# Thirty-two messages in flight instead of sixteen, in three of six gather-and-add passes of a graph network on one core

## The chip, the core and the metric

The kernel runs on one core of one Trainium2 chip. Its time is device microseconds of one execution, start to end. The engines named below work side by side, each from an instruction stream of its own: TensorE (PE) multiplies matrices, its weight loads have rows of their own (PEld), VectorE (DVE) and ScalarE (ACT) do elementwise work, GpSimd (POOL) issues the indirect DMAs, SyncE (SP) issues plain DMAs. Each waits for the others by semaphores alone.

## What is computed

Four graph-network blocks on 6250 nodes with 128 features and 106250 edges sorted by destination, with a layer norm after each. The parts that matter here have one pattern, a sum over the edges that arrive at a node:

```python
# block 0 and the two sage layers
msg = x[src]                                            # a row of the table for each edge
s = jax.ops.segment_sum(msg, dst, num_segments=n)       # summed by destination
# block 3
h = jnp.einsum('nd,rdo->rno', x, W)                     # a table for each of 8 relations
msg = h[edge_type, src] * edge_weight[:, None]
out = out + jax.ops.segment_sum(msg, dst, num_segments=num_nodes)
```

The attention layer (`gat`) and the relational layer (`rgcn`) between them are such sums too, with weights for each edge. Block 2 runs an edge network over the edges in order of their source.

## The kernel before

The edges stand in 832 tiles of 128 (`T` = 832). One function, `aggregate`, does a whole pass over them. It is called six times, for `block0`, `sage1`, `sage2`, `gat`, `rgcn` and `block3`; a seventh pass of the same shape, the edge network, has 880 tiles and code of its own (L1988).

For tile t, a pass does four things, on three engines:

- POOL gathers the 128 source rows by an indirect DMA into one of `U` = 16 message buffers (L374). Its 832 gathers are written out one after the other, not in a loop. From the 17th on, each waits until the tile that used the same buffer before is done (`tile_done`, L373).
- DVE makes the tile's one-hot matrix (L388, or L385 where edges have weights): it says which row of a window of 128 nodes each edge belongs to. There are 16 places for one-hots, and DVE makes them eight tiles (`HU`) ahead of its adds.
- PE multiplies message by one-hot into one of 8 PSUM windows (L556) and raises `tile_done`. Ahead of each pair of tiles it waits until DVE has added what stood in the two windows before (`window_used`), then for the one-hot (`hot_ready`), and for the gather (`gathered[u]`).
- DVE adds the window to the accumulator in SBUF at a place that it reads from the table of bases (L476). The bases of eight tiles are loaded into registers at once (L291).

PE and DVE run this as a hardware loop of `ITERS` = 52 turns of 16 tiles (L575 and L509). DVE's order within a turn is: one-hot of tile u+8, wait for tile u (for the second of its pair), add of tile u. `sage1` and `block3` have rows of 128 floats, `sage2` of 256, and so two windows to a tile. At the start of `sage1` and `sage2` DVE clears the accumulator (L453); `block3` starts from one already filled.

Between two passes stand other stages, on the nodes (weights, norms, tables that the next pass gathers from), and POOL's scatter of records, also by indirect DMAs. The scatter stage of block 2 (L2122 to L2241) is the one that runs hardware loops on all engines and no gathers.

Of the kernel before, what the change touches and what calls it, by code (L numbers as in the profile page):

```python
# [26 lines left out]
P = 128  # L27
NODES, EDGES = 6250, 106250
C = 128
# [7 lines left out]
TAIL = NODES - (NT - 1) * P  # L37
U = 16
HU = U // 2
# [26 lines left out]
assert EW * P >= T * P and EDGES // EW >= 16  # L66
assert NT == NG * GN and EB * P >= T + HU and NODES + P <= ACCW and NT <= ITERS
assert T * P - EDGES < 2 * P
# [241 lines left out]

def aggregate(nc, m, phase, table, index, weights, blocks, clear=True, degree=False, clears_tables=False, places_edges=False, own=False, fuses=None, loads=(), records=None, bias=None):

# [3 lines left out]

    e = m.edge
    heads = max(1, len(weights))
    row = heads * blocks * P
    outs = 2 if degree else blocks  # L320
    n = e.passes
    e.passes += 1
    hots0, e.hots = e.hots, e.hots + (T + HU) * heads
    turns0, done0, used0 = n * ITERS, n * T, n * T + HU
    with ExitStack() as ctx:
        sb, pb, sem = place(nc, ctx, phase)
        message = [sb(f"message{u}", [P, row]) for u in range(U)]
        hot = sb("hot", [P, U, heads * P])
        banks = [pb(f"windows{k}", [P, 2, outs, P]) for k in range(HU // 2)]
        ps = [banks[k // 2][:, k % 2] for k in range(HU)]  # L330
        inside = pb("inside", [P, 1024])[:, 0:T] if places_edges else None
# [36 lines left out]
        @block.gpsimd  # L368
        def _(pool):
            for it in range(ITERS):  # L370
                for u in range(U):
                    if it > 0:
                        pool.wait_ge(e.tile_done, done0 + (it - 1) * U + u + 1)  # L373
                    pool.indirect_dma_start(message[u][:], None, table,  # L374
                                            bass.IndirectOffsetOnAxis(ap=index[:, it * U + u:it * U + u + 1], axis=0)).then_inc(e.gathered[u], 16)
            if records and not places_edges:
                pool.wait_ge(weights_in, 16 * len(loads))
                records.write_early(pool)

        @block.vector  # L380
        def _(dve):
# [62 lines left out]
            if places_edges:  # L444
# [4 lines left out]
                nc.vector.tensor_copy(position[:, T - 1:T], dump[:, 1:2]).then_inc(placed, 1)  # L449
            if turns0 == 0:  # L450
                nc.vector.memset(m.norm[:], 0.0).then_inc(e.window_used, HU)
            if clear:
                nc.vector.memset(m.acc[:, 0:outs, :], 0.0).then_inc(cleared, 1)  # L453
                dve.wait_ge(cleared, 1)
            for u in range(HU):
                one_hot(slice(u, u + 1), u)
            def turn(it, nodes_too, part=None, n=None, blocks_placed=0, first_block=0, bias=None):
                for u in range(U):
# [9 lines left out]
                    if part == "place" and u in (6, 14)[:blocks_placed]:  # L468
                        dve.wait_ge(ranked, first_block + n * blocks_placed + u // HU + 1)
                    one_hot(bass.ds(it * U + u + HU, 1), (u + HU) % U)  # L470
                    dve.wait_ge(e.tile_done, done0 + it * U + (u | 1) + 1)
                    dve.wait_ge(e.window_used, used0 + it * U + u)
                    window = m.acc[:, 0:outs, bass.ds(base[k], P)]
                    if nodes_too and own and u == 10:
                        dve.wait_ge(own_used, it + 1)
                    nc.vector.tensor_tensor(window, window, ps[k], ALU.add).then_inc(e.window_used, 1)  # L476
                    if nodes_too and own and u == 2:
# [25 lines left out]
            elif own or fuses:  # L503
                with dve.Fori(0, NT, 1) as it:
                    turn(it, True)
                with dve.Fori(NT, ITERS, 1) as it:
                    turn(it, False)
            else:
                with dve.Fori(0, ITERS, 1) as it:  # L509
                    turn(it, False)  # L510
# [6 lines left out]
        def _(pe):  # L517
# [22 lines left out]
            def turn(it, nodes_too, starts=False):  # L540
                for u in range(U):
                    k = u % HU
                    if u % 2 == 0:
                        pe.wait_ge(e.window_used, used0 + it * U + u + 2 - HU)
                    if starts and u == HU:
# [5 lines left out]
                    pe.wait_ge(e.hot_ready, hots0 + (it * U + u + 1) * heads)  # L551
                    pe.wait_ge(e.gathered[u], 16 * (turns0 + it + 1))
                    for b in range(blocks):
# [20 lines left out]
            else:  # L574
                with pe.Fori(0, ITERS, 1) as it:  # L575
                    turn(it, False)
# [1963 lines left out]
class EdgeSemaphores:  # L2540

    def __init__(self, sem):
        self.passes, self.hots = 0, 0
        self.gathered = [sem(f"gathered{u}") for u in range(U)]
        self.hot_ready, self.tile_done, self.window_used = sem("hot_ready", "tile_done", "window_used")


def gnn_blocks(nc, a):
    with ExitStack() as ctx:
# [36 lines left out]
        with nc.cleanup_on_exit(), ExitStack() as scope:  # L2586
# [9 lines left out]
            with ExitStack() as weights:  # L2596
                kept, _, _ = place(nc, weights, "weights")
                w, records = Sage1(kept, a), Records(m, kept, sem, "sage1")
                aggregate(nc, m, "sage1", m.t_x, m.src, [], 1, clears_tables=True, loads=[*w.loads, records.load], records=records)
                after_sage1(nc, m, a, w, records)  # L2600
            w, records = Sage2(scoped, a), Records(m, scoped, sem, "sage2")
            aggregate(nc, m, "sage2", m.t_s1, m.src, [], 2, loads=[*w.loads, records.load], records=records)
            after_sage2(nc, m, a, w, records)
# [22 lines left out]
        with ExitStack() as by_source:  # L2626
# [9 lines left out]
            with ExitStack() as scope:  # L2636
                scoped, _, _ = place(nc, scope, "third")
                m.acc = scoped("acc", [P, 1, ACCW])
                after_block2(nc, m, a, w)
                aggregate(nc, m, "block3", m.t_rel8.rearrange("n (r f) -> (n r) f", f=C), m.src8, [m.w_edge], 1, clear=False)  # L2640
                after_block3(nc, m, a)
# [21 lines left out]
```

## Time and profile before

| | us |
|---|---|
| time, median of 3 runs (9335.77 to 9339.21) | 9337.53 |
| span of the profiled execution | 11291.9 |
| POOL busy in the profiled execution | 6814.7 |
| PE busy | 5780.6 |
| DVE busy | 4723.1 |

The profile is of one execution, and that one took 1954.4 us longer than the timed ones. A sum over rows of the profile is a sum in its time; what stands in it but not in a timed run has to be told apart. In a row of a timeline the number in square brackets is how long the engine was idle before, and what ended that; "issue" means that the profile shows nothing that the engine waited for, "remote" that the releaser isn't shown. In a table of stretches the busy times (with counts) are followed by the granted clock of TensorE, the busy share of the DMA engines and GB/s.

### The profile page before, as it was taken

What the parts mean: (1) busy time and instruction counts of PE and PEld (TensorE: products, weight loads), DVE (VectorE), ACT (ScalarE), POOL (GpSimd) and SP (SyncE); (2) the same over time, 40 slices, a digit from 0 to 9 for tenths busy, and PEclk for the clock granted to TensorE, in tenths of its full rate; (3) what the DMA queues carried; (4) which work ended last, traced back from release to release, by engine and by line L of the source; (5) the groups of instructions that cost most, each with busy time, mean ns of one, the idle gap of its engine ahead of it and who ended that gap; (6) DMA issues with size and microseconds to landing.
All of it is one profiled execution on the core that took longest, in us unless ns stands there. A gap on an engine that the chain in (4) does not pass through costs nothing. (4 is left out here: it accounts for less than half of the span.)

```text
span 11291.9 us, 135050 instructions
## 1 busy us (share of the span) xinstructions
PE 5780.6 (51%) x30105; PEld 4841.3 (43%) x30105; DVE 4723.1 (42%) x16306; ACT 1133.8 (10%) x2570; POOL 6814.7 (60%) x7484
## 2 busy tenths in 40 slices
PE   5555333334555544291777764344355556963333
PEld 4555323334554422161777733333244445833332
DVE  6666333333444401185666623333311213833334
ACT  0000000000000001180000000000122223820000
POOL 5666666665666654507666646666566665836665
PEclk6666555556666666555999975555666667975555
DMA  2111121112333311001666621111356655531111
GB/s 77 45 45 45 24 58 46 46 46 76 90 90 90 88 36 48 1 7 49 186 186 186 185 90 46 46 45 46 70 154 158 159 153 143 159 112 46 46 46 47
DMA packets 666146, 935.82 MB, mean 83 GB/s; under 512 B 276164, under 2 KB 445164, under 8 KB 665500
## 3 DMA queue, kind: packets, MB, share of 16 engines
q0 software_dynamic: 271328, 605.65, 20.2%
q1 hardware_dynamic: 295136, 324.43, 9.4%
q10 hardware_dynamic: 99548, 4.42, 0.7%
q14 instruction: 107, 0.88, 0.0%
q8 instruction: 27, 0.44, 0.0%
HBM read 790.93 MB, written 143.03 MB: 83 GB/s over the span
## 5 line engine op out<-in xcount | busy, mean ns | idle before, releaser
L556 PE MATMUL sage_windows<-sage_hot,sage_message 128*128 128x128 f32 x4992 | 1082.9, 394 | 1345.2 <-DVE sage_hot L388 595.5
L556 PE MATMUL block_windows<-block_hot,block_message 128*128 128x128 f32 x3328 | 943.1, 417 | 1292.2 <-DVE third_acc L476 429.6
L556 PEld LDWEIGHTS sage_windows<-sage_hot,sage_message 128*128 128x128 f32 x4992 | 972.9, 293 | 1455.5 <-issue 805.3
L556 PEld LDWEIGHTS block_windows<-block_hot,block_message 128*128 128x128 f32 x3328 | 762.0, 300 | 1419.7 <-issue 805.4
L1988 POOL DMA_INDIRECT eh_message<-t_q,all_position x880 | 833.2, 947 | 521.4 <-issue 243.4
L374 POOL DMA_INDIRECT block_message<-t_rel,all_src x832 | 790.2, 950 | 573.5 <-issue 210.4
L476 DVE TENSOR_TENSOR first_acc<-first_acc,sage_windows 128x128 f32 (+1 forms) x1664 | 590.9, 355 | 1179.0 <-remote 634.5
L374 POOL DMA_INDIRECT rgcn_message<-t_rel,all_src x832 | 789.6, 949 | 475.8 <-issue 204.0
L374 POOL DMA_INDIRECT gat_message<-t_h,all_src x832 | 790.3, 950 | 461.4 <-remote 202.8
L556 PE MATMUL gat_windows<-gat_hot,gat_message 128*128 128x128 f32 x6656 | 900.8, 292 | 327.9 <-issue 216.5
L374 POOL DMA_INDIRECT sage_message<-t_s,all_src x832 | 789.8, 949 | 460.4 <-issue 196.0
L374 POOL DMA_INDIRECT block_message<-in_x,all_src x832 | 790.4, 950 | 442.2 <-issue 210.8
L374 POOL DMA_INDIRECT sage_message<-t_x,all_src x832 | 788.2, 947 | 440.9 <-issue 209.5
L556 PEld LDWEIGHTS gat_windows<-gat_hot,gat_message 128*128 128x128 f32 x6656 | 848.8, 206 | 376.7 <-issue 373.1
L556 PE MATMUL rgcn_windows<-rgcn_hot,rgcn_message 128*128 128x128 f32 x1664 | 440.9, 435 | 577.1 <-DVE second_acc_rgcn L476 265.4
L2045 PE MATMUL eh_ps<-eh_hot,eh_window 128*128 128x128 f32 x1760 | 504.4, 382 | 387.6 <-issue 252.5
L2018 DVE TENSOR_SCALAR_CACHE_REDUCE eh_hot<-eh_low_rows,all_column 128x128 f32<-128x128 bf16 x880 | 243.8, 342 | 1082.9 <-DMA eh_low_rows<-t_low 870.0
L556 PEld LDWEIGHTS rgcn_windows<-rgcn_hot,rgcn_message 128*128 128x128 f32 x1664 | 374.6, 317 | 638.5 <-issue 469.5
L388 DVE TENSOR_SCALAR sage_hot<-all_iota,all_rel 128x128 f32<-128x128 f32 x1680 | 510.7, 306 | 314.3 <-issue 254.6
L590 POOL DMA_INDIRECT t_rec<-attention_records,all_position x347 | 364.1, 1049 | 456.5 <-POOLq L1145 345.6
L2045 PEld LDWEIGHTS eh_ps<-eh_hot,eh_window 128*128 128x128 f32 x1760 | 395.7, 277 | 469.1 <-issue 327.2
L385 DVE TENSOR_SCALAR gat_hot<-all_iota,all_rel,all_alpha 128x128 f32<-128x128 f32 x1680 | 513.4, 355 | 36.0 <-issue 34.2
(429 smaller groups left out, 10362.0 us busy)
## 6 DMA issues: line engine op xcount, KB each, us to landing
eh_window<-t_p SPq DMA_DIRECT2D x880, 64.0 KB
t_hidden<-eh_hidden SPq DMA_DIRECT2D x110, 512.0 KB
sc_rows<-t_hidden SPq DMA_DIRECT2D x110, 512.0 KB, 3.5
eh_low_rows<-t_low SPq DMA_DIRECT2D x110, 256.0 KB
t_rel<-n_h SPq DMA_DIRECT2D x49, 512.0 KB, 2.6
eh_message<-t_q,all_position POOLq DMA_INDIRECT x880
block_message<-in_x,all_src POOLq DMA_INDIRECT x832
sage_message<-t_x,all_src POOLq DMA_INDIRECT x832
```

The lines of the kernel that those rows point to most:

```text
L374: pool.indirect_dma_start(message[u][:], None, table, bass.IndirectOffsetOnAxis(ap=index[:, it * U + u:it * U + u + 1], axis=0)).then_inc( ...
L385: ins = nc.vector.tensor_scalar(hot[:, u, k * P:(k + 1) * P], m.iota[:], m.rel[:, t], weights[k][:, t], ALU.is_equal, ALU.mult)
L388: ins = nc.vector.tensor_scalar(hot[:, u, :], m.iota[:], m.rel[:, t], None, ALU.is_equal)
L476: nc.vector.tensor_tensor(window, window, ps[k], ALU.add).then_inc(e.window_used, 1)
L556: last = nc.tensor.matmul(ps[k][:, b, :], message[u][:, f:f + P], hot[:, u, j * P:(j + 1) * P], start=(j == 0), stop=(j == heads - 1))
L590: pool.indirect_dma_start(m.t_rec, bass.IndirectOffsetOnAxis(ap=m.position[:, t0 + n:t0 + n + 1], axis=0), records[:, n, :], None).then_in ...
L1988: pool.indirect_dma_start(message[:, u, :], None, m.t_q, bass.IndirectOffsetOnAxis(ap=m.dst[:, it * U + u:it * U + u + 1], axis=0)).then_i ...
L2018: nc.vector.tensor_scalar(hot[:, q, e], rows, m.column[:], 0.0, ALU.is_equal, ALU.add, accum_out=m.of_source[:, bass.ds(it * U + q * QU + ...
L2045: nc.tensor.matmul(ps[q][:, e], window[:, u, :], hot[:, q, e], start=False, stop=False, skip_group_check=True)
```

## The change

Three of the six calls, `sage1`, `sage2` and `block3`, get `deep=True`. In them U is 32 instead of 16: 32 message buffers, 32 one-hots, 16 PSUM windows in place of 8, each pair of them in a bank of its own (all eight banks), one-hots made 16 tiles ahead instead of 8, and a loop of 26 turns of 32 tiles. POOL's gathers stay 832, of the same rows in the same order; the first 32 of them wait for no buffer. Sixteen semaphores are added, one to a message buffer. The passes `block0`, `gat` and `rgcn` are as they were.

```diff
-U = 16
+SHALLOW, DEEP = 16, 32
+U = SHALLOW
...
     e = m.edge
+    U = DEEP if deep else SHALLOW
+    AHEAD_OF_ADDS, ROUNDS = U // 2, T // U
...
-    hots0, e.hots = e.hots, e.hots + (T + HU) * heads
-    turns0, done0, used0 = n * ITERS, n * T, n * T + HU
+    hots0, e.hots = e.hots, e.hots + (T + AHEAD_OF_ADDS) * heads
+    turns0, done0, used0 = tuple(e.turns[0:U]), n * T, n * T + HU
+    for u in range(U):
+        e.turns[u] += ROUNDS
...
-        banks = [pb(f"windows{k}", [P, 2, outs, P]) for k in range(HU // 2)]
-        ps = [banks[k // 2][:, k % 2] for k in range(HU)]
+        banks = [pb(f"windows{k}", [P, 2, 2 if deep else outs, P]) for k in range(AHEAD_OF_ADDS // 2)]
+        ps = [banks[k // 2][:, k % 2, 0:outs] for k in range(AHEAD_OF_ADDS)]
...
-            for it in range(ITERS):
+            for it in range(ROUNDS):
                 for u in range(U):
                     if it > 0:
                         pool.wait_ge(e.tile_done, done0 + (it - 1) * U + u + 1)
...
-            for u in range(HU):
+            for u in range(AHEAD_OF_ADDS):
                 one_hot(slice(u, u + 1), u)
...
-                    one_hot(bass.ds(it * U + u + HU, 1), (u + HU) % U)
+                    one_hot(bass.ds(it * U + u + AHEAD_OF_ADDS, 1), (u + AHEAD_OF_ADDS) % U)
...
-                    nc.vector.tensor_tensor(window, window, ps[k], ALU.add).then_inc(e.window_used, 1)
+                    nc.vector.tensor_tensor(window, window, ps[u % AHEAD_OF_ADDS], ALU.add).then_inc(e.window_used, 1)
...
-                with dve.Fori(0, ITERS, 1) as it:
+                with dve.Fori(0, ROUNDS, 1) as it:
                     turn(it, False)
...
-                    k = u % HU
+                    k = u % AHEAD_OF_ADDS
                     if u % 2 == 0:
-                        pe.wait_ge(e.window_used, used0 + it * U + u + 2 - HU)
+                        pe.wait_ge(e.window_used, used0 + it * U + u + 2 - AHEAD_OF_ADDS)
...
-                    pe.wait_ge(e.gathered[u], 16 * (turns0 + it + 1))
+                    pe.wait_ge(e.gathered[u], 16 * (turns0[u] + it + 1))
...
-                with pe.Fori(0, ITERS, 1) as it:
+                with pe.Fori(0, ROUNDS, 1) as it:
                     turn(it, False)
...
-        self.gathered = [sem(f"gathered{u}") for u in range(U)]
+        self.gathered = [sem(f"gathered{u}") for u in range(DEEP)]
...
-                aggregate(nc, m, "sage1", m.t_x, m.src, [], 1, clears_tables=True, loads=[*w.loads, records.load], records=records)
+                aggregate(nc, m, "sage1", m.t_x, m.src, [], 1, deep=True, clears_tables=True, loads=[*w.loads, records.load], records=records)
...
-            aggregate(nc, m, "sage2", m.t_s1, m.src, [], 2, loads=[*w.loads, records.load], records=records)
+            aggregate(nc, m, "sage2", m.t_s1, m.src, [], 2, deep=True, loads=[*w.loads, records.load], records=records)
...
-                aggregate(nc, m, "block3", m.t_rel8.rearrange("n (r f) -> (n r) f", f=C), m.src8, [m.w_edge], 1, clear=False)
+                aggregate(nc, m, "block3", m.t_rel8.rearrange("n (r f) -> (n r) f", f=C), m.src8, [m.w_edge], 1, deep=True, clear=False)
```

## Rows read from the trace of the kernel before

**Rows 1.** Cores: span of the profiled execution in us, mean granted TensorE clock.
```profile
core 0: 11291.9 us, clock 0.662
```
**Rows 2.** Stretches: sage1, sage2, scatter, block3; us, then busy PE, PEld, DVE, ACT, POOL.
```profile
1428.00:2629.00 1201.00, 432.68 (x1664) 364.22 (x1664) 418.89 (x1674) 0.00 (x0) 792.15 (x836) 0.54 0.18 47
...
2721.00:3944.00 1223.00, 650.22 (x3328) 608.64 (x3328) 507.32 (x1673) 0.00 (x0) 793.71 (x836) 0.69 0.32 91
...
9475.00:10034.00 559.00, 465.94 (x3085) 377.62 (x3084) 366.31 (x1408) 373.34 (x686) 299.71 (x660) 0.92 0.49 156
10034.00:11237.00 1203.00, 444.70 (x1664) 372.38 (x1664) 434.03 (x1671) 0.00 (x0) 790.21 (x832) 0.54 0.17 45
```
**Rows 3.** Groups by line, POOL: x count | busy, mean ns | idle before <- releasers.
```profile
L374 POOL DMA_INDIRECT block_message<-t_rel,all_src x832 | 790.2, 950 | 573.5 <-issue 210.4 <-ACTq L325 173.8 <-remote 118.3
L374 POOL DMA_INDIRECT sage_message<-t_s,all_src x832 | 789.8, 949 | 460.4 <-issue 196.0 <-remote 141.3 <-PE sage_windows L556 79.6
...
L374 POOL DMA_INDIRECT sage_message<-t_x,all_src x832 | 788.2, 947 | 440.9 <-issue 209.5 <-remote 130.1 <-PE sage_windows L556 62.9
...
L1421 POOL DMA_INDIRECT softmax_rows<-t_self,all_last_edge x49 | 46.4, 947 | 16.0 <-issue 14.6 <-DMA t_rec<-attention_records,all_position 1.4
```
**Rows 4.** Timeline of POOL between the stages, nothing else at work: start, us, what.
```profile
5233.26 0.95 POOL L1421 DMA_INDIRECT softmax_rows<-t_self,all_last_edge  x1 [0.30 <-issue]
```
**Rows 5.** Gathers of sage1, sage2 and block3: duration min/median/max, first and last start.
```profile
L374 POOL DMA_INDIRECT sage_message<-t_x,all_src x832: 942/947/1061, 1428.4 to 2618.2; - x167
L374 POOL DMA_INDIRECT sage_message<-t_s,all_src x832: 943/949/1066, 2721.2 to 3927.1; - x167
...
L374 POOL DMA_INDIRECT block_message<-t_rel,all_src x832: 942/947/1162, 10034.0 to 11223.0; - x167
```
**Rows 6.** Timeline of the start of block3.
```profile
10033.67 2.14 DVE L385 TENSOR_SCALAR block_hot<-all_iota,all_rel,all_w_edge 128x128 f32<-128x128 f32 x8
10034.04 1.16 POOL L374 DMA_INDIRECT block_message<-t_rel,all_src  x1 [173.81 <-ACTq L325]
...
10036.71 0.80 PE L556 MATMUL block_windows<-block_hot,block_message 128*128 128x128 f32 x2 [7.03 <-DMA block_message<-t_rel,all_src]
...
10039.14 0.29 DVE L476 TENSOR_TENSOR third_acc<-third_acc,block_windows 128x128 f32 x1 [3.33 <-PE block_windows L556]
```
**Rows 7.** Timeline within sage1, about the longest wait of its gathers.
```profile
1999.99 3.77 PE L556 MATMUL sage_windows<-sage_hot,sage_message 128*128 128x128 f32 x16 [0.80 <-DVE sage_hot L388]
...
2000.33 0.29 DVE L476 TENSOR_TENSOR first_acc<-first_acc,sage_windows 128x128 f32 x1
...
2000.76 0.29 DVE L476 TENSOR_TENSOR first_acc<-first_acc,sage_windows 128x128 f32 x1
...
2014.09 0.29 DVE L476 TENSOR_TENSOR first_acc<-first_acc,sage_windows 128x128 f32 x1 [2.52 <-issue]
...
2021.14 0.29 DVE L476 TENSOR_TENSOR first_acc<-first_acc,sage_windows 128x128 f32 x1 [1.17 <-remote]
2021.32 0.95 POOL L374 DMA_INDIRECT sage_message<-t_x,all_src  x1 [3.27 <-remote]
```
**Rows 8.** Busy time and count of sage1's multiplies and gathers from its start.
```profile
1428.00:2003.90 575.90, 206.27 (x800) 174.30 (x800) 382.59 (x404) 0.55 0.19 50
1428.00:2018.40 590.40, 208.68 (x808) 176.15 (x808) 393.36 (x415) 0.55 0.19 50
```
**Rows 9.** Waits of POOL by releaser, in sage1, sage2, block3: us, times, longest.
```profile
POOL sage_message L374 <- PE sage_windows L556: 62.9, 74, 3.0
...
POOL sage_message L374 <- PE sage_windows L556: 79.6, 64, 2.1
...
POOL block_message L374 <- PE block_windows L556: 71.0, 75, 3.5
```
**Rows 10.** Groups by line, PE at the first instructions of a new stretch of code.
```profile
L2339 PE MATMUL n_ps<-by_source_relation_w,by_source_summed 128*128 128x128 f32 x98 | 13.7, 297 | 9.2 <-PEq L2630 9.2
...
L886 PE MATMUL n_ps_t<-all_ident,all_x 128*128 128x128 f32 x49 | 8.8, 299 | 7.9 <-PEq L325 4.2 <-issue 3.7
```

More of the change, by code:

```diff
@@ L66 @@
 assert EW * P >= T * P and EDGES // EW >= 16
-assert NT == NG * GN and EB * P >= T + HU and NODES + P <= ACCW and NT <= ITERS
+assert T % DEEP == 0 and NT == NG * GN and EB * P >= T + DEEP // 2 and NODES + P <= ACCW and NT <= ITERS
 assert T * P - EDGES < 2 * P
@@ L308, in fill_records, with aggregate @@
     sp.wait_ge(written, 16)
-def aggregate(nc, m, phase, table, index, weights, blocks, clear=True, degree=False, clears_tables=False, places_edges=False, own=False, fuses=None, loads=(), records=None, bias=None):
+def aggregate(nc, m, phase, table, index, weights, blocks, deep=False, clear=True, degree=False, clears_tables=False, places_edges=False, own=False, fuses=None, loads=(), records=None, bias=None):
     e = m.edge
+    U = DEEP if deep else SHALLOW
+    AHEAD_OF_ADDS, ROUNDS = U // 2, T // U
     heads = max(1, len(weights))
@@ L449, in _ @@
                 nc.vector.tensor_copy(position[:, T - 1:T], dump[:, 1:2]).then_inc(placed, 1)
-            if turns0 == 0:
+            if done0 == 0:
                 nc.vector.memset(m.norm[:], 0.0).then_inc(e.window_used, HU)
@@ L2542, in __init__ @@
     def __init__(self, sem):
-        self.passes, self.hots = 0, 0
-        self.gathered = [sem(f"gathered{u}") for u in range(U)]
+        self.passes, self.hots, self.turns = 0, 0, [0] * DEEP
+        self.gathered = [sem(f"gathered{u}") for u in range(DEEP)]
         self.hot_ready, self.tile_done, self.window_used = sem("hot_ready", "tile_done", "window_used")
```

## The prediction

> **What bounds the kernel now.** The cores view comes first: the profiled execution spans 11291.9 us [rows 1], the median of the timed runs is 9337.5, so the profiled one has 1954.4 us that timed runs don't have. Whatever wait of the profile I want to take away, I must first ask whether a timed run has it.
>
> Next the table of stretches. In sage1, sage2 and block3 POOL is busy 790 to 794 us of 1201 to 1223, more than any other engine [rows 2]. The groups by line show what that is: 832 gathers of 0.95 us each in each pass [rows 3]. The same gather between two stages, where nothing else works, takes 0.95 us and comes 0.30 us after the one before, with no releaser but "issue" [rows 4]: POOL by itself starts a gather every 1.25 us, and 831 such steps are 1038.8 us. From first to last gather the three passes take 1189.8, 1205.9 and 1189.0 us [rows 5]. So POOL waits 151.0 + 167.1 + 150.2 = 468 us in them, and the rest is its own pace. Depth can touch these 468 us alone; the gathers stay 832 to a pass.
>
> Then the other side: how fast can PE and DVE take the tiles? At the start of block3, before anything is behind, the first gather starts at 10034.04, PE multiplies it at 10036.71 for 0.80 us, waiting for that DMA and nothing else, and DVE adds it at 10039.14, held by PE (it waits for both tiles of its pair) [rows 6]. A buffer is thus needed for 2.67 + 0.80 = 3.47 us, in which POOL starts 2.8 gathers. Three buffers would do in such a stretch; there are sixteen. When tiles stand ready, two adds of DVE start 0.43 us apart, and PE does 16 multiplies, two to a tile, in 3.77 us, 0.47 us a tile [rows 7]. In sage2 PE has four to a tile and is busy 650.22 us for 832 tiles, 0.78 us each [rows 2]. All are below 1.25.
>
> So why does POOL wait at all? The timeline within sage1 shows it. DVE's adds last 0.29 us throughout, but the one at 2014.09 comes after 2.52 us of "issue", in which the profile shows nothing waited for. The longest wait of POOL, 3.27 us, ends at 2021.32, and DVE gets going at 2021.14 [rows 7]. That gather is the 416th (415 are counted up to 2018.4 [rows 8]) and needs the buffer of the 400th tile. PE's 800 multiplies up to 2003.9 are 400 tiles [rows 8]: by the trace the tile was multiplied 17 us before. Sixteen buffers were not too few for the work; in stretches of some ten us everything crawls, instructions and signals alike. I take the crawl to be the profiled execution's own: if the other four passes wait like these three, all seven wait 7/3 x 468 = 1093 us (an estimate), and a timed run is shorter than the profiled one by more than that.
>
> **The change part by part.**
>
> - The gathers: 832 before and after, 0.95 + 0.30 us each [rows 4]. Change: 0. Sixteen more of them wait for no buffer at a pass's start; the 17th starts 16 x 1.25 = 20 us after the first, against 3.47 us until a tile is done in the clean start [rows 6], so it wouldn't have waited. Change: 0.
> - Buffers and windows, the point of the change: what they can bridge in a timed run is a hold-up of PE or DVE over 20 us, now 40. The price isn't shown by a profile that crawls. From above it is nothing gained; from below, all that POOL waits for PE by the profile's own releasers: 62.9 + 79.6 + 71.0 = 213.5 us in 213 waits [rows 9], less the 0.30 us that each gap has anyway, 150 us; at the far end all 468. I take 0, since the clean start is nearest to a run without a crawl.
> - One-hots made ahead: 16 in place of 8 before the first add. Eight take 2.14 us [rows 6], three passes 6.4 us. DVE makes them while the first gather is on its way, PE needs only the first one, and its first 16 tiles need no add now. What is queued behind them on DVE is the first add, which nobody waits for until the 17th tile, 20 us on. Cost 0; with that cover gone, 6.4.
> - The loops: 26 turns of 32, so 78 back jumps fewer in the three passes on each of PE and DVE, and twice the instructions between two. A turn has 32 x 1.25 = 40 us at POOL's pace, and PE's part is 32 x 0.47 = 15. A gain there is hidden; a loss is too, up to 25 us a jump. Not hidden is a stop after the last gather. The nearest rows are PE's first instructions in a new stretch of code, 4.2 and 9.2 us [rows 10]; both once in each of three passes are 40 us. I take 0.
> - The eight PSUM banks, the sixteen semaphores, the later count of `gathered`: PE writes the window that DVE isn't reading, as before. No instruction is added on POOL, SP or ACT, and no DMA moves past another. Change: 0.
>
> The sum is 0: 9337.5 us timed. In the profile's own time I expect 11291.9 less whatever part of the 468 us deeper buffers bridge while it crawls; a span that falls with a time that doesn't would be this theory's sign.
>
> A rule that speaks against the change: DVE's and PE's bodies double, and nothing in the rows shows a jump back that costs more than the gaps of rows 7. The Trainium skill, Runtime: NRT & Kernel Launch, section Instruction fetch mechanics, says that an engine streams instructions in blocks, keeps two of them, and that a taken branch to one no longer held must wait for a fetch. By the row, the turn's cost is 0 net; by the page, a body of twice the length is likelier to lie across blocks. In these passes the sum is 0 by both, as a jump has 25 us of cover; elsewhere it isn't, and that is the second rival.
>
> **The rivals.**
>
> *The waits are real and depth removes them (faster).* A timed run would crawl too, only less, and the profile names PE as POOL's releaser in 213 waits [rows 9]. If these go, the time is 9337.5 - 150 = 9188; if all 468 go, 8869. Against it: the tile of the longest wait had been multiplied 17 us earlier [rows 8], the clean start needs three buffers [rows 6], and the timed runs are shorter by more than the passes wait.
>
> *Later loops get dearer (slower).* The three bodies lengthen PE's and DVE's streams, and all code behind them moves. The place where that can hurt is block2's scatter, the stage of 559 us whose loops run on all engines with no gathers to set the pace; PE is busy 466 us of it [rows 2], so a stop of PE or DVE shows. Its loops on PE and DVE have 54 turns (L2241, L2203). If a body there comes to lie so that each jump back must fetch, at 4.2 us [rows 10] that is 227 us: 9565. It decides as soon as one such body crosses a limit that it didn't cross before; below that it costs nothing. For it: the code does move. Against it: nothing in the profile shows that a position matters. A move can take such a stop away too.
>
> **How the numbers follow.** Within 0.2% of the median is 9318.9 to 9356.2, about what a measurement of this kernel can tell from no change. No change has 0.76: pace and clean start speak for it, and it needs only that timed runs don't crawl as the profiled one did. Faster has 0.13, nearly all of it the first rival. Slower has 0.11: 0.07 the second rival, 0.04 the exposed one-hots and stops. The range goes from 9287, a third of the 150 us, to 9384, that is 9337.5 + 6.4 + 40. It leaves out about 0.09 below and 0.08 above.
>
> **What would show it.** Right: POOL's gathers keep 0.95 + 0.30 us; at the start of block3 PE still multiplies a tile about 2.7 us after its gather starts; the timed median stays within 19 us, even if the three passes shorten in the profile. Wrong: the time falls by more than 100 us and the three passes come near 1039 us from first to last gather, then timed runs did wait for buffers; or the scatter stage grows by over 50 us, then the code's place matters; or gathers last longer than 0.95 us with 32 buffers in use.

## The result, and the profile after

| | before | after |
|---|---|---|
| median of the timed runs, us | 9337.97 | 9357.17 |
| their range, us | 9333.59 to 9342.59 | 9355.52 to 9359.69 |
| span of the profiled execution, us | 11291.9 [rows 1] | 9354.0 |

The changed kernel is 19.2 us slower: a ratio of 1.0021, with a 95% interval of 1.0013 to 1.0029. It had been forecast as no change, 9337 us, with 9287 to 9384 as its range.

The profiled execution of the changed kernel is not stretched as the one of [rows 1] was. First the cores, then the gathers of the three changed passes (duration min/median/max, first and last start).

```profile
core 0: 9354.0 us, clock 0.650
```

```profile
L379 POOL DMA_INDIRECT sage_message<-t_x,all_src x832: 940/944/1071, 1235.0 to 2273.0; - x167
L379 POOL DMA_INDIRECT sage_message<-t_s,all_src x832: 942/946/1027, 2342.5 to 3381.8; - x167
...
L379 POOL DMA_INDIRECT rgcn_message<-t_rel,all_src x832: 940/944/1063, 5386.9 to 6424.5; - x167
L379 POOL DMA_INDIRECT block_message<-t_rel,all_src x832: 940/944/1160, 8252.6 to 9290.4; - x167
```

They answer to [rows 5]: 1038.0, 1039.3 and 1037.8 us from first to last gather, where the stretched profile of before had 1189.8, 1205.9 and 1189.0. That looks like the 468 us of waiting taken away. But rgcn, which still has sixteen buffers, takes 1037.6. The three changed passes and the unchanged rgcn alike go at GpSimd's own 1.25 us a gather.

The start of block3 answers to [rows 6], and the scatter stage to its row in [rows 2] (us; then busy PE, PEld, DVE, ACT, POOL).

```profile
8252.64 1.16 POOL L379 DMA_INDIRECT block_message<-t_rel,all_src  x1 [170.56 <-ACTq L330]
...
8255.84 0.80 PE L561 MATMUL block_windows<-block_hot,block_message 128*128 128x128 f32 x2 [7.57 <-DMA block_message<-t_rel,all_src]
```

```profile
7684.00:8252.00 568.00, 466.87 (x3099) 380.76 (x3099) 366.63 (x1405) 373.23 (x686) 307.59 (x660) 0.92 0.46 155
```

TensorE multiplies 3.20 us after the first gather starts (2.67 in [rows 6]) and waits for nothing but that DMA. In a pass nothing is lost and nothing gained. The scatter stage, in which no gather is changed, is 568 us against 559. Its VectorE rows show where: first the group of its one-hots, then two successive turns of its loop.

```profile
L2192 DVE TENSOR_TENSOR sc_hot<-all_iota,all_alpha 128x256 f32<-128x256 f32 x220 | 101.6, 462 | 18.6 <-issue 18.6
```

```profile
7904.21 0.43 DVE L2192 TENSOR_TENSOR sc_hot<-all_iota,all_alpha 128x256 f32<-128x256 f32 x1 [0.35 <-issue]
...
7910.56 0.43 DVE L2192 TENSOR_TENSOR sc_hot<-all_iota,all_alpha 128x256 f32<-128x256 f32 x1 [0.35 <-issue]
```

One turn is 6.35 us, and its first instruction after the jump back comes after 0.35 us in which nothing is waited for. The other place is the end of a changed pass. This is the end of sage1, then the first store of GpSimd after gat, an unchanged pass.

```profile
2278.12 0.97 POOL L620 DMA_INDIRECT t_rec<-weights_records_sage,all_position  x1 [0.30 <-issue]
...
2278.62 0.29 DVE L481 TENSOR_TENSOR first_acc<-first_acc,sage_windows 128x128 f32 x1
...
2287.44 1.94 PE L891 MATMUL n_ps_t<-all_ident,all_x 128*128 128x128 f32 x8 [9.57 <-PEq L330]
2287.44 1.93 DVE L912 TENSOR_TENSOR first_acc<-first_acc,all_inv_degree 128x512 f32<-128x512 f32 x3 [8.53 <-PEq L330]
2288.04 0.97 POOL L620 DMA_INDIRECT t_rec<-weights_records_sage,all_position  x1 [8.95 <-POOLq L330]
...
5277.85 0.97 POOL L620 DMA_INDIRECT t_rec<-second_records_gat,all_position  x1 [5.18 <-POOLq L330]
```

VectorE's last add is over at 2278.91, and all engines stand until GpSimd has left its block, the code of one pass (L330): its next store starts 8.95 us after the one of 2278.12 is over. In gat it is 5.18. What lasts there is GpSimd's drain, an instruction that stands at the end of its block; the trace records it, and no view lists it as work. The expectations below count to the end of the drain, 0.89 us less than such a row: 8.06 there is 8.95 here, and 4.30 is 5.19.

### The profile page after: what moved, and what is told of

It reads as the page before. It is cut to its first block and busy times, and to the rows that moved or that the text cites. A ratio compares the mean times of both kernels' runs of the same rounds, so it can differ in the third digit from the quotient of the medians.

```text
span 9354.0 us, 134528 instructions
## 1 busy us (share of the span) xinstructions
PE 6698.2 (72%) x30105; PEld 5051.5 (54%) x30105; DVE 4804.8 (51%) x16330; ACT 1137.3 (12%) x2570; POOL 6807.1 (73%) x7484
## 5 line engine op out<-in xcount | busy, mean ns | idle before, releaser
L561 PE MATMUL sage_windows<-sage_hot,sage_message 128*128 128x128 f32 x4992 | 1555.1, 448 | 637.5 <-DMA sage_message<-t_x,all_src 392.6
L561 PEld LDWEIGHTS sage_windows<-sage_hot,sage_message 128*128 128x128 f32 x4992 | 1133.4, 305 | 1059.2 <-issue 648.5
L561 PE MATMUL block_windows<-block_hot,block_message 128*128 128x128 f32 x3328 | 1243.8, 476 | 534.2 <-DMA block_message<-t_rel,all_src 404.2
L561 PEld LDWEIGHTS block_windows<-block_hot,block_message 128*128 128x128 f32 x3328 | 813.9, 304 | 955.8 <-issue 464.6
L561 PEld LDWEIGHTS gat_windows<-gat_hot,gat_message 128*128 128x128 f32 x6656 | 796.1, 191 | 306.9 <-DVE gat_hot L390 151.1
L561 PE MATMUL rgcn_windows<-rgcn_hot,rgcn_message 128*128 128x128 f32 x1664 | 630.7, 483 | 391.6 <-DMA rgcn_message<-t_rel,all_src 369.1
L2050 PE MATMUL eh_ps<-eh_hot,eh_window 128*128 128x128 f32 x1760 | 470.6, 360 | 409.3 <-DMA eh_message<-t_q,all_position 389.7
L561 PEld LDWEIGHTS rgcn_windows<-rgcn_hot,rgcn_message 128*128 128x128 f32 x1664 | 417.7, 312 | 599.1 <-DVE rgcn_hot L390 308.7
L2050 PEld LDWEIGHTS eh_ps<-eh_hot,eh_window 128*128 128x128 f32 x1760 | 367.5, 259 | 481.4 <-issue 467.3
L481 DVE TENSOR_TENSOR third_acc<-third_acc,block_windows 128x128 f32 x832 | 237.4, 285 | 523.0 <-PE block_windows L561 522.6
```

The costliest lines, as they stand in the source:

```text
L481: nc.vector.tensor_tensor(window, window, ps[u % AHEAD_OF_ADDS], ALU.add).then_inc(e.window_used, 1)
L561: last = nc.tensor.matmul(ps[k][:, b, :], message[u][:, f:f + P], hot[:, u, j * P:(j + 1) * P], start=(j == 0), stop=(j == heads - 1))
L2050: nc.tensor.matmul(ps[q][:, e], window[:, u, :], hot[:, q, e], start=False, stop=False, skip_group_check=True)
```

## The experiments

All totals are against the kernel before, timed on the same chip as the run in question. Of the two theories, one is for each place: theory 1 for the ends of the passes, theory 2 for the scatter loop.

**The kernel before, once more.** No edit.

> The kernel before, unchanged, for a second profile. The changed kernel is 19.2 us longer; its trace shows two places that could hold this: the end of each of the three changed passes, where GpSimd leaves its block 7.9 to 8.2 us after its last DMA (4.4 in the two unchanged passes gat and rgcn), and the 54 turns of the scatter stage, 6.35 us each against 6.19. Theory 1 (both places, 3 x 3.75 + 54 x 0.16 = 19.9 us): if this profile is not stretched as the first one was, its span is some 19 us under the changed kernel's 9354.0, the three passes end 4.4 us after GpSimd's last DMA, and the scatter turn is 6.19. Rival (the passes always ended late and the time is elsewhere): they end about 8 us after it here too. Ratio 1.000.

Measured: 9336.01 us, ratio 1.0000 (0.9991 to 1.0009). Its profile is not stretched this time. Cores, gathers of sage1 and block3, the end of sage1, and the group of the scatter one-hots:

```profile
core 0: 9346.5 us, clock 0.649
```

```profile
L374 POOL DMA_INDIRECT sage_message<-t_x,all_src x832: 940/945/1067, 1239.5 to 2278.7; - x167
...
L374 POOL DMA_INDIRECT block_message<-t_rel,all_src x832: 940/945/1162, 8246.7 to 9285.7; - x167
```

```profile
2283.83 0.97 POOL L615 DMA_INDIRECT t_rec<-weights_records_sage,all_position  x1 [0.31 <-issue]
...
2289.39 1.93 DVE L907 TENSOR_TENSOR first_acc<-first_acc,all_inv_degree 128x512 f32<-128x512 f32 x3 [5.11 <-PEq L325]
2289.99 0.97 POOL L615 DMA_INDIRECT t_rec<-weights_records_sage,all_position  x1 [5.19 <-POOLq L325]
```

```profile
L2187 DVE TENSOR_TENSOR sc_hot<-all_iota,all_alpha 128x256 f32<-128x256 f32 x220 | 101.8, 463 | 11.5 <-issue 11.4
```

With sixteen buffers the passes take 1039.2 and 1039.0 us: the waits of [rows 5] and [rows 9] were the stretched execution's own. Both places are found. The end of sage1 takes 5.19 us, 3.76 less than in the changed kernel; the scatter one-hots have 11.4 us of "issue" before them against 18.6, and the turn is 6.18 to 6.19 us, its jump back 0.21:

```profile
7902.64 0.43 DVE L2187 TENSOR_TENSOR sc_hot<-all_iota,all_alpha 128x256 f32<-128x256 f32 x1 [0.21 <-issue]
...
7908.82 0.43 DVE L2187 TENSOR_TENSOR sc_hot<-all_iota,all_alpha 128x256 f32<-128x256 f32 x1 [0.21 <-issue]
```

The span, 9346.5, is only 7.5 under the changed kernel's, not the 19 expected. The two profiled runs themselves were timed at 9348.35 and 9355.76, the first 12.3 us above the median of its kernel, the second 1.4 below, so the sum below is made from rows and set against medians.

**Semaphores without buffers.**

```diff
-        message = [sb(f"message{u}", [P, row]) for u in range(U)]
+        message = [sb(f"message{u}", [P, row]) for u in range(SHALLOW)]
...
-                    if it > 0:
-                        pool.wait_ge(e.tile_done, done0 + (it - 1) * U + u + 1)
-                    pool.indirect_dma_start(message[u][:], None, table,
+                    if it * U + u >= SHALLOW:
+                        pool.wait_ge(e.tile_done, done0 + it * U + u - SHALLOW + 1)
+                    pool.indirect_dma_start(message[u % SHALLOW][:], None, table,
```

> The changed kernel with 32 semaphores for the gathers and loop bodies of 32 tiles, but 16 message buffers, each gather waiting for the tile 16 before it. Theory 1a (GpSimd's late exit comes from the number of semaphores its gathers signal): the three passes still end about 8 us after the last DMA, total +19 us on the kernel before. Theory 1b (it comes from the buffers, 32 in flight): they end after 4.4 us, total +8.6 us (the scatter turns alone).

**Buffers without semaphores.** The changed kernel with the same wait for the tile 16 before, 32 buffers, and:

```diff
-                                            bass.IndirectOffsetOnAxis(ap=index[:, it * U + u:it * U + u + 1], axis=0)).then_inc(e.gathered[u], 16)
+                                            bass.IndirectOffsetOnAxis(ap=index[:, it * U + u:it * U + u + 1], axis=0)).then_inc(e.gathered[u % SHALLOW], 16)
...
-                    pe.wait_ge(e.gathered[u], 16 * (turns0[u] + it + 1))
+                    pe.wait_ge(e.gathered[u % SHALLOW], 16 * (turns0 + it * (U // SHALLOW) + u // SHALLOW + 1))
```

> The changed kernel with 32 message buffers and loop bodies of 32 tiles, but 16 semaphores for the gathers and at most 16 gathers ahead. Theory 1a (semaphores): the three passes end after 4.4 us, total +8.6 us on the kernel before. Theory 1b (buffers): they end after about 8 us, total +19 us. Both expect the scatter turn at 6.35.

Measured: with 32 semaphores and 16 buffers 9356.39 us, +20.5, ratio 1.0020 (1.0011 to 1.0029); with 16 semaphores and 32 buffers 9345.2 us, +9.3, ratio 1.0010 (1.0001 to 1.0019). The first store after GpSimd's exit from sage1, in the one and in the other:

```profile
2292.39 0.97 POOL L620 DMA_INDIRECT t_rec<-weights_records_sage,all_position  x1 [8.94 <-POOLq L330]
```

```profile
2282.94 0.96 POOL L618 DMA_INDIRECT t_rec<-weights_records_sage,all_position  x1 [5.19 <-POOLq L328]
```

The late exit follows the semaphores and not the buffers: theory 1b falls.

**VectorE's program moved, and nothing else.** A one-column memset each, into a tile that nobody reads:

```diff
+        pad = sb("pad", [P, 92]) if phase in ("gat", "rgcn") else None
...
+            for i in range(92 if pad is not None else 0):
+                nc.vector.memset(pad[:, i:i + 1], 0.0)
```

> The kernel before with 184 one-column memsets on VectorE (92 at the start of gat and of rgcn, beside the first gathers), so that VectorE's program reaches the scatter stage 184 instructions later, as in the changed kernel; passes as before. Theory 2 (the scatter turn is dearer because VectorE's loop lies elsewhere in its program): turn 6.35, total +8.6 us. Rival 2a (TensorE's longer program or something that the deep passes leave behind does it): turn 6.19, total 0.

Measured: 9344.11 us, +8.2, ratio 1.0009 (1.0000 to 1.0018). The turn of the scatter loop is 6.33 us, and

```profile
L2192 DVE TENSOR_TENSOR sc_hot<-all_iota,all_alpha 128x256 f32<-128x256 f32 x220 | 101.3, 461 | 18.0 <-issue 18.0
```

No deep pass is in this kernel. Where VectorE's loop lies in its program is enough to make it dearer; rival 2a falls.

**Other numbers of semaphores.**

```diff
+    S = {"sage1": 8, "block3": 64}.get(phase, U)
+    V = max(U, S)
...
-                    if it > 0:
-                        pool.wait_ge(e.tile_done, done0 + (it - 1) * U + u + 1)
+                    lag = min(S, U)
+                    if it * U + u >= lag:
+                        pool.wait_ge(e.tile_done, done0 + it * U + u - lag + 1)
...
-                                            bass.IndirectOffsetOnAxis(ap=index[:, it * U + u:it * U + u + 1], axis=0)).then_inc(e.gathered[u], 16)
+                                            bass.IndirectOffsetOnAxis(ap=index[:, it * U + u:it * U + u + 1], axis=0)).then_inc(gathered[(it * U + u) % S], 16)
```

> The kernel before with 8 semaphores for the gathers of sage1 (at most 8 ahead), 16 in sage2 as before, and 64 in block3 (16 buffers; TensorE's loop body has 64 tiles in 13 turns, VectorE's program is as before). Theory 1a, with a price for each semaphore: from 16 to 32 the end of GpSimd's block moved from 4.30 to 8.06 us after the last DMA where a store comes last, 0.235 us each, and with 32 it was 7.75 us behind the last gather. With 64 in block3 it would be 7.75 + 32 x 0.235 = 15.3 us behind the last gather against 4.7 to 5.0 with 16: total +10.5 us on the kernel before. In sage1 8 semaphores would take up to 1.9 us off the 4.30. Rival 1c (a step between 16 and 32, not a price for each): block3 ends 7.75 us after its last gather, total +2.9 us, and sage1 stays at 4.30. If sage1 waits for buffers with 8 ahead, its passes of 1.25 us a gather get longer; expected is no such wait, since a tile is done 3.4 to 4.1 us after its gather is issued, some 3 gathers.

Measured: 9343.62 us, +6.0, ratio 1.0006 (0.9997 to 1.0015). After sage1 with 8, and after sage2 with 16:

```profile
2290.28 0.96 POOL L622 DMA_INDIRECT t_rec<-weights_records_sage,all_position  x1 [8.62 <-POOLq L331]
...
3396.03 0.97 POOL L622 DMA_INDIRECT t_rec<-first_records_sage,all_position  x1 [5.19 <-POOLq L331]
```

Both versions fall. A price for each semaphore would have made 64 the latest, 15.3 us; its drain ended 6.76 us after the last gather. And 8 should have been earlier than 16; it was 3.43 us later. A step between 16 and 32 doesn't say that either. The total is the sum of the two ends: 3.43 in sage1, and 2.04 in block3, where VectorE's first instruction after the pass waited 2.46 us against 0.42 in the kernel before.

**The scatter loop put back, once in each kind of kernel.** The same memsets, 36 in gat and 36 in rgcn, added first to the changed kernel, then to the one with 32 buffers and 16 semaphores.

> The changed kernel with 72 one-column memsets on VectorE (36 in gat, 36 in rgcn), so that its scatter loop lies 184 + 72 = 256 instructions behind its place in the kernel before. Theory 2, with a price that repeats every 256 instructions: scatter turn back at 6.19, total +19.2 - 8.6 = +10.6 us on the kernel before. Rival 2b (the price does not repeat with 256, or goes by the distance from the program's start): turn 6.3 or more, total +19.

> Both causes undone, everything else of the change kept: 32 message buffers, 32 one-hots, sixteen partial sums in eight banks, 26 turns of 32 tiles, but 16 semaphores for the gathers, and 72 memsets that put VectorE's scatter loop 256 instructions behind its old place. Theories 1a and 2: total 0 +- 2 us against the kernel before; the gathers keep 1.25 us. If buffers, banks or longer loop bodies brought anything in the timed runs, the total would be negative here: the whole of it.

Measured: the first 9347.14 us, +9.6, ratio 1.0010 (1.0001 to 1.0019); the second 9338.77 us, +1.2, ratio 1.0001 (0.9992 to 1.0010). Rows of the first (the scatter one-hots, the store after sage1), then of the second (the same, and sage1's gathers):

```profile
L2197 DVE TENSOR_TENSOR sc_hot<-all_iota,all_alpha 128x256 f32<-128x256 f32 x220 | 101.7, 463 | 11.6 <-issue 11.4
```

```profile
2288.72 0.97 POOL L625 DMA_INDIRECT t_rec<-weights_records_sage,all_position  x1 [8.95 <-POOLq L330]
```

```profile
L2195 DVE TENSOR_TENSOR sc_hot<-all_iota,all_alpha 128x256 f32<-128x256 f32 x220 | 101.5, 462 | 11.5 <-issue 11.4
```

```profile
2286.03 0.96 POOL L623 DMA_INDIRECT t_rec<-weights_records_sage,all_position  x1 [5.19 <-POOLq L328]
```

```profile
L377 POOL DMA_INDIRECT sage_message<-t_x,all_src x832: 940/944/1062, 1236.4 to 2274.7; - x167
```

Each cause goes away by itself, and with both gone, the rest of the change (32 buffers, 32 one-hots, sixteen partial sums in eight banks, 26 turns of 32) is worth +1.2 us, which is no difference: the interval is 0.9 thousandths, some 8 us, to either side. Not in the second kernel is the depth itself, since its gathers wait for the tile 16 before. For that the passes speak: from first to last gather sage1 took 1038.0 us with 32 ahead and 1039.2 with 16.

**Fewer gathers ahead.**

```diff
+            lag = {"sage1": 8, "sage2": 4, "block3": 3}.get(phase, U)
...
-                    if it > 0:
-                        pool.wait_ge(e.tile_done, done0 + (it - 1) * U + u + 1)
+                    if it * U + u >= lag:
+                        pool.wait_ge(e.tile_done, done0 + it * U + u - lag + 1)
```

> The kernel before with fewer gathers ahead: a gather waits for the tile 8 before it in sage1, 4 before it in sage2, 3 before it in block3 (16 in all three before). The prediction's step 2 says that a buffer is needed again after 2.8 gathers; by the undisturbed traces a tile is done 3.4 to 4.1 us after its gather is issued. Theory: sage1 unchanged (8 x 1.25 = 10.0 us), sage2 unchanged or nearly (4 x 1.25 = 5.0), block3 slower: 3 x 1.25 = 3.75 us is short of about 3.9 plus the wait's own delay, so some 4.1 / 3 = 1.37 us a gather, 832 x 0.12 = +100 us. Rival (timed runs need many buffers, as the first profile's waits said): sage1 and sage2 get longer as well, by hundreds of us.

Measured: 9367.08 us, +29.5, ratio 1.0032 (1.0020 to 1.0045). Gathers of the three passes, then GpSimd's waits for TensorE in both sage passes (us, times, longest):

```profile
L375 POOL DMA_INDIRECT sage_message<-t_x,all_src x832: 940/944/1060, 1234.5 to 2273.8; - x167
L375 POOL DMA_INDIRECT sage_message<-t_s,all_src x832: 940/946/1003, 2339.9 to 3395.7; - x167
...
L375 POOL DMA_INDIRECT block_message<-t_rel,all_src x832: 938/944/1161, 8250.5 to 9301.8; - x167
```

```profile
POOL sage_message L375 <- PE sage_windows L557: 233.2, 708, 10.0
```

With 8 ahead sage1 takes 1039.3 us: nothing. With 4 ahead sage2 takes 1055.8, 14.8 more than the 1041.0 of the kernel before, and the longest wait, 10.0 us, is near its start. With 3 ahead block3 takes 1051.3, 12.3 more, not 100: a tile is mostly done within 3 x 1.25 us. The +100 expected there was wrong, and the rival, which wanted hundreds of us in sage1 and sage2, falls.

**What about the semaphores makes an exit late?**

```diff
+    kind, S = {'sage1': ('foreign', 16), 'sage2': ('round', 4), 'gat': ('round', 8), 'rgcn': ('round', 8), 'block3': ('round', 8), 'block0': ('round', 8)}.get(phase, ("round", U))
...
+        if kind == "round":
+            return e.gathered[t % S]
+        if kind == "foreign":
+            return e.gathered[U + t % U]
```

> The kernel before with other semaphores for the gathers, pass by pass; a gather waits for the tile as many before it as there are semaphores: block0, gat, rgcn and block3 8, sage1 16 that no pass had used before, sage2 4. The end of a pass, counted from the end of GpSimd's last DMA to the end of its drain, was 4.30 us with 16 semaphores (a store last) and 8.06 with 32, but 7.73 with 8 in sage1 and, with no store after the gathers, 4.7 to 5.0 with 16, 7.75 with 32, 6.76 with 64. Theory 3 (any number but 16 makes the end late, whatever the pass): 7.7 in gat and rgcn, 7.4 in block0 and block3, and sage1, with 16 new ones, 4.30. Rival 3a (late is what differs from the passes before, so semaphores whose use changes from pass to pass): gat, rgcn and block3 fall back to 4.3 to 5.0 once 8 is the rule, and sage1's new ones make it late. sage2 with 4 tells nothing that is predicted; its gathers wait some 16 us in all, as in the run with 4 ahead.

Measured: 9379.5 us, a single run beside 9342.1 for the kernel before; the late ends and the waits of 8 and 4 ahead are both in it. After sage1, sage2 and gat:

```profile
2295.10 0.97 POOL L636 DMA_INDIRECT t_rec<-weights_records_sage,all_position  x1 [5.19 <-POOLq L341]
...
3418.43 0.97 POOL L636 DMA_INDIRECT t_rec<-first_records_sage,all_position  x1 [6.33 <-POOLq L341]
...
5309.87 0.97 POOL L636 DMA_INDIRECT t_rec<-second_records_gat,all_position  x1 [8.62 <-POOLq L341]
```

The drains of gat and rgcn ended 7.73 us after the last DMA, those of block0 and block3 7.42, that of sage1 4.30, as theory 3 had it: it doesn't matter which pass it is or whether the semaphores were used before. Rival 3a falls. Four semaphores gave 5.45, between the two. With fewer semaphores these passes also had fewer gathers ahead, 8 or 4, and that is not the cause: in the run before this one, with 8 ahead in sage1 and 4 in sage2 but sixteen semaphores, both ends are at 4.30. The first store after its sage1:

```profile
2285.07 0.97 POOL L616 DMA_INDIRECT t_rec<-weights_records_sage,all_position  x1 [5.19 <-POOLq L325]
```

```diff
+        second = t // U >= ITERS // 2 if kind in ("first_half", "second_half") else t // U >= ITERS - 2
+        if kind == "first_half":
+            second = not second
+        return e.gathered[t % U + (U if second else 0)]
```

> The kernel before with 32 semaphores in three passes, but never more than 16 of them in turn: sage1 signals one sixteen in its first 416 gathers and the other in its last 416, sage2 the other way round, block3 changes to the second sixteen for its last 32 gathers. Theory 3b (what counts is the order of the last gathers, sixteen in turn): ends as with 16, 4.30 us after the last DMA in sage1 and sage2, 4.7 to 5.0 in block3. Rival 3c (each semaphore signalled anywhere in the pass counts): 8.06, 8.06 and 7.75, as with 32 in turn.

Measured: 9332.5 us, a single run beside 9342.1. After sage1:

```profile
2283.65 0.96 POOL L636 DMA_INDIRECT t_rec<-weights_records_sage,all_position  x1 [3.23 <-POOLq L341]
```

Neither: sage1 and sage2 ended 2.35 us after the last DMA, earlier than with one sixteen, and block3 at 4.68. The same 32 semaphores, each signalled 26 times, make an exit of 8.06 us in turn and of 2.35 in two halves. So it is neither how many there are nor how often each is signalled; the order of the signals decides. The last gathers alone don't, since one sixteen in turn all through ends at 4.30.

**Is the early exit worth having?** The same halves, in gat and rgcn as well, and not in block3.

> The kernel before with two sixteens of semaphores in sage1, sage2, gat and rgcn, one for the first 416 gathers of a pass and the other for the last 416 (in the run with such halves, sage1 and sage2 ended 2.35 us after GpSimd's last DMA instead of 4.30; all else as before). By the order of the last gathers' signals (theory 3d): four ends at 2.35 instead of 4.30, -7.8 us on the kernel before, about 9330. Rival 3e (the early ends there belonged to those two passes): gat and rgcn stay at 4.30, -3.9 us. At 0.08% the larger of the two is at the edge of what the timed runs tell.

Measured: 9333.53 us, -6.8, ratio 0.9991 (0.9982 to 1.0000). After sage1 and after gat:

```profile
2284.23 0.97 POOL L635 DMA_INDIRECT t_rec<-weights_records_sage,all_position  x1 [3.23 <-POOLq L341]
...
5268.95 0.96 POOL L635 DMA_INDIRECT t_rec<-second_records_gat,all_position  x1 [3.23 <-POOLq L341]
```

All four ends are 1.95 us shorter, so 7.8 us are expected and 6.8 measured; the interval just reaches no change. It is the largest gain of the versions timed more than once, and no more than a hint.

**Another place for the scatter loop.** The memsets again, 64 in gat and 64 in rgcn.

> The kernel before with 128 memsets on VectorE (64 in gat, 64 in rgcn): its scatter loop lies 128 instructions behind its old place, half of the 256 after which the old price came back. Theory 2 (the price of the jump back goes by the place): a turn between 6.1 and 6.35 us, between -4 and +9 us on the kernel before; if the price came back with 128 too, 6.19 and 0. Rival 2c (any place but the old one and its repeats is dear): 6.33 and +8.

Measured: 9340.13 us, -0.2, ratio 1.0000 (0.9991 to 1.0009).

```profile
L2192 DVE TENSOR_TENSOR sc_hot<-all_iota,all_alpha 128x256 f32<-128x256 f32 x220 | 101.7, 463 | 11.5 <-issue 11.4
```

The old price is back with 128 instructions as it was with 256 (the run with 72 memsets in the changed kernel); with 184 it is dear. Rival 2c falls.

**The sum.** From the rows: the ends cost 8.95 - 5.19 = 3.76 us in sage1, the same in sage2 (drains of 8.06 against 4.30), and in block3 2.67, where the trace has VectorE's first instruction after the pass waiting 3.09 us in the changed kernel and 0.42 in the kernel before:

```profile
9299.37 1.09 DVE L2425 TENSOR_TENSOR n_scaled<-third_acc,all_inv_degree 128x896 f32<-128x896 f32 x1 [3.09 <-PEq L330]
```

```profile
9291.93 1.09 DVE L2420 TENSOR_TENSOR n_scaled<-third_acc,all_inv_degree 128x896 f32<-128x896 f32 x1 [0.42 <-PEq L325]
```

The scatter one-hots take 349.0 us from first to last start in the changed kernel, 339.6 in the kernel before.

| kernel | ends | scatter | sum | measured |
|---|---|---|---|---|
| the change | 10.2 | 9.4 | 19.6 | 19.2 |
| semaphores without buffers | 10.5 | 7.9 | 18.4 | 20.5 |
| buffers without semaphores | 0 | about 8 | 8 | 9.3 |
| VectorE moved alone | 0 | 7.9 | 7.9 | 8.2 |
| the change, loop put back | 10.2 | 0.9 | 11.1 | 9.6 |
| both put back | 0 | 0 | 0 | 1.2 |

The measured differences have intervals of some 8 us to either side, so the total alone could not be split in two; the split is the rows'.

## Why the prediction missed, and where it held

*What bounds the passes: held.* GpSimd's 1.25 us a gather is the pace of the three passes in every profile that is not stretched, 1038 to 1041 us with 16, with 32, and in sage1 with 8 ahead.

*The crawl is the profiled execution's own: held, and now shown.* The same kernel before has a second profile with a span of 9346.5 us and no such waits. The rival that took them for real, and would have given 9188 or 8869, falls with it. The seven passes together, from first to last gather, are 1219 us longer in the first profile than in the second; the estimate was 1093.

*Three buffers would do: nearly.* Three ahead cost 12.3 us in block3, one part in 85 of the pass. What the step left out is the start of sage2, where four ahead wait 10 us at once.

*Buffers, windows, one-hots, gathers and longer loop bodies at 0: held together,* by the kernel with both causes put back, +1.2 us with 0.9 thousandths to either side. They were not tried one by one, and the 32 gathers ahead are not in that kernel; for them stand the passes, 1038.0 us against 1039.2 in sage1.

*"the sixteen semaphores ... No instruction is added on POOL ... Change: 0": the step that failed.* It looked for added instructions, and there are none; but GpSimd's exit from the block costs by the order in which its gathers signalled, 10.2 us in the three passes. The step before it came near: "Not hidden is a stop after the last gather", bounded by 40 us and taken at 0. The place was right, the mechanism was not: it expected TensorE to stop at new code, and TensorE and VectorE wait for GpSimd.

*The second rival, taken at nothing in the sum: right in its place and in that moved code does it, wrong in the fetch and, by a factor of about 25, in the price.* VectorE's loop in block2's scatter did get dearer because its code moved, and the stage has no gathers that hide it, as the rival said. But a turn costs 0.17 us more (9.4 / 54), not the 4.2 of [rows 10], so the stage grew by 9.4 us and not by 227. The sign set for it, a stage longer by over 50 us, was too coarse to catch it. The rows of TensorE's first instructions were the wrong neighbour: the 4.2 us of L886 have the exit of the pass's block (L325) as their releaser, and in the second profile of before the same exit is GpSimd's drain; they are no price of new code. The rival's "crosses a limit" isn't shown: 128 and 256 instructions further the price was the old one, with 184 it was not.

The place of the loop changes what its jump back costs: 0.21 us of "issue" in the kernel before, 0.35 in the changed one, 0.33 to 0.34 with 184 memsets. A fetch of code in each turn it is not. The profile's page counts the packets that bring instructions; first the second profile of the kernel before, then the run with 184 memsets:

```profile
q14 instruction: 107, 0.88, 0.0%
q8 instruction: 27, 0.44, 0.0%
```

```profile
q14 instruction: 109, 0.89, 0.0%
q8 instruction: 27, 0.44, 0.0%
```

That is two packets more in the whole execution, for a program with 184 instructions more, and the loop jumps back over fifty times. The Trainium skill, Runtime: NRT & Kernel Launch, section Instruction fetch mechanics, has a taken branch wait for a fetch where its target is no longer held. The packets speak against that as the cause here. In the deep passes, where the bodies doubled, the sum was 0, as the prediction had it.

*No change as the verdict: missed by a little.* 19.2 us is 0.21%, just beyond the 0.2% that was set for no change. Two costs of some ten us each, both taken at 0, lie on the path. That 9357 lies within the range of 9287 to 9384 is in good part luck: its upper end was made of 6.4 us for one-hots and 40 us for TensorE's stops at new code, and neither is what cost.

What stays open: by which rule the order of the signals sets GpSimd's exit (2.35, 4.30, 5.45, 7.73 and 8.06 us after a last store were seen; all but 5.45, which was seen once, came back in other passes and runs with their order), and by which rule the place of a loop sets the price of its jump, where it is no fetch.

## What to carry to other kernels

Before pricing a wait that a profile shows, set the profile's span against the timed median, and where it is much longer take a second profile: waits may be in the one and not in the other. When a kernel is bound by one engine's pace, look at what stands after the last instruction of each pass and at loops in stages without that engine; an edit that adds nothing to the pace can still cost there. A change of about 0.1% may come from where other loops now lie, and a few idle instructions ahead of them tell that apart from the edit itself.

## What the runs showed that was not expected

GpSimd's drain after 832 gathers lasts by the order of the semaphores that they signal: 4.30 us after the last store with 16 in turn, 7.73 with 8, 8.06 with 32, 5.45 with 4, and 2.35 with one sixteen for half of the pass and another for the rest. VectorE's jump back in one and the same loop costs 0.21 us of "issue" in one place of the program and 0.33 to 0.35 in another, with no packet of instructions for each turn. And two profiled executions of one kernel differ by 1945 us, 11291.9 and 9346.5, while its timed runs agree within 0.2%.
